# Deformable sampling: four corner taps by plain transfers, the TensorE pick on even tiles only, and taps that lend their slot

### What does this kernel compute?

```python
x = x + L0_conv(ln(x));  t = t + L0_ffn(ln(t))
x = x + L1_conv(ln(x));  t = t + L1_ffn(ln(t))
# L1_conv: G = 8 groups of 32 channels, K = 9 taps
v = (x @ v_w + v_b).reshape(b, h, w, G, C)
deform = (x @ qd_w + qd_b).reshape(b, h, w, G, K, 2)
scale = (x @ qs_w).reshape(b, h, w, G, K, 1) + dscale
deform = (deform + prior) * sigmoid(scale) * 6.0
weights = (x @ qw_w + qw_b).reshape(b, h, w, G, K)
px, py = ww + deform[..., 0], hh + deform[..., 1]
# four corners of floor(px), floor(py); a corner outside the image counts as 0
samp = sum over the 4 corners of v[b, yc, xc, g] * valid * bilinear weight
out = einsum('bhwgkc,bhwgk->bhwgc', samp, weights).reshape(b, h, w, G * C) @ out_w + out_b
```

### What was edited?

Three things are done in one diff. First, the table's rows now hold all 8 groups, with 33 (PAD) empty pixels ahead, and the 4 corner taps of the two nearest groups come by plain strided DMAs from SyncE, at fixed shifts of the tile (8 DMAs of 64 KB a tile). Their weights are moved to the shift that holds their row; where a tile has a pixel whose corner taps don't lie on these shifts, a bit is set and GpSimd gathers the four again. Second, TensorE's pick and VectorE's one-hot matrices are made for even tiles only; for odd tiles group 0 is fetched by 9 unconditional indirect DMAs into an extra ring slot. Third, in the five masked groups the taps stand in mirrored pairs, and where the first tap of a pair has no cover at a pixel, it takes over the row and the weight of the second, and the second gives up its cover. The preparation on VectorE gets the instructions for this (PREP_LINKS 24 to 34).

```diff
-TAP_ORDER = (0, 2, 6, 8, 1, 3, 5, 7, 4)
+TAP_ORDER = (0, 2, 6, 8, 3, 5, 1, 7, 4)
+GM = GD - GA
...
+PAD = SHIFTS[-1]
+SLOTS = 2 * GD + 1
+EXTRA = 2 * GD
+SEQUENCE = (*range(GD + 3), EXTRA, *range(GD + 3, 2 * GD))
...
+            def corner_blocks(b, parity, pairs):
+
+                if pairs[0] == 0:
+                    for n in range(VT):
+                        wait_alone(sp, p_tab[n], 16 * (T // VT) * (b + 1))
+                for i in range(2 * pairs[0], 2 * pairs[-1] + 2):
+                    for d in range(GA):
+                        slot = i % 2 * GD + d
+                        wait_alone(sp, g_free[slot], b * (T // 2) + i // 2 + 1)
+                        for r, shift in enumerate(SHIFTS):
+                            first = i * P + shift
+                            sp.dma_start(ring[:, slot, r, :],
+                                         tables[parity][first:first + P, (GP + d) * ROW:(GP + d + 1) * ROW]).then_inc(g_blocks[d + i % 2 * GA], 16)
...
-                        for d in range(GD):
-                            slot = s * GD + d
+                        for d in range(GD) if s == 0 else (0, 1, 2, GD, *range(3, GD)):
+                            slot = s * GD + d if d < GD else EXTRA
...
-                            always = KC if d < GA else 0
-                            for k in range(always):
-                                gather(k)
...
+                            if d == GD:
+                                for k in range(K):
+                                    gather(k)
+                                pool.reg_add(due[slot], due[slot], 16 * K)
+                                landed(SEQUENCE[SEQUENCE.index(slot) - LAG])
+                                continue
...
+                            if d < GA:
+                                with pool.If((word & 1) != 0):
+                                    wait_alone(pool, g_blocks[d + s * GA], 16 * KC * (use + 1))
+                                    pool.sem_inc(g_again, 1)
+                                    for k in range(KC):
+                                        gather(k)
...
-                            mm = sampled(bank(2 * (i % 2) + half)[:, q * GD * GC:(q + 1) * GD * GC],
-                                         XS16, i * P + SHIFTS[2 * half + q], GP * GC, V_COLS)
+                            mm = sampled(bank(2 * (i % 2) + half)[:, q * G * GC:(q + 1) * G * GC],
+                                         XS16, i * P + SHIFTS[2 * half + q], 0, V_COLS)
...
+                    for p in range(PARTS):
...
+                        for k in range(KP):
+                            for i in range(T):
+                                for part in range(2):
+                                    mm = nc.tensor.matmul(P_PICK[p][:, k * P:(k + 1) * P],
...
+                    for g in ORDER:
+                        summed(tile0, 0, g)
+
+                    tile = tile0 + 1
+                    wait_alone(pe, o_cp, 2 * tile0 + 1)
+                    for n, g in enumerate(ORDER):
+                        if g == 0:
+                            project(tile0, 0)
+                        summed(tile, 1, g)
...
+                corners = spots[:, :, :, 0:KC]
+                for j in range(KC):
+                    compared = V.tensor_tensor(same[j][:, :, :, 0:KC], corners,
+                                               around[:, :, :, j:j + 1].broadcast_to([P, T, GA, KC]), ALU.is_equal)
+                link(V.tensor_tensor(apart, around[:, :, :, :], corners, ALU.subtract))
+                for g in range(GA):
+                    found = V.tensor_reduce(out=regular[:, :, g], in_=same_all[:, :, :, g, 0:KC], op=ALU.add, axis=AX.XY)
+                link(found)
+                link(V.tensor_scalar(regular, regular, KC - 0.5, None, ALU.is_gt))
+                V.tensor_scalar(astray, regular, -1.0, 1.0, ALU.mult, ALU.add)
...
                 for j in range(KC):
-                    shifted = V.tensor_tensor(moved[j], near[:, :, :, KC:K, :],
-                                              same[j].unsqueeze(4).broadcast_to([P, T, GA, KL, 4]), ALU.mult)
+                    shifted = V.tensor_tensor(moved[j], near,
+                                              same[j].unsqueeze(4).broadcast_to([P, T, GA, K, 4]), ALU.mult)
...
+                link(V.tensor_scalar(uncovered, kept, 0.0, None, ALU.is_equal))
+                V.tensor_tensor(step, given_row, kept_row, ALU.subtract)
+                V.tensor_tensor(lent_cover, given, uncovered, ALU.mult)
+                for g in range(GM):
+                    lending = V.tensor_tensor(lent[:, :, g], by_weight[:, :, g, :, 1, :],
+                                              uncovered[:, :, g].unsqueeze(3).broadcast_to([P, T, 3, 4]), ALU.mult)
+                link(lending)
+                link(V.tensor_tensor(step, step, uncovered, ALU.mult))
+                V.tensor_tensor(kept_row, kept_row, step, ALU.add)
+                for g in range(GM):
+                    V.tensor_tensor(by_weight[:, :, g, :, 0, :], by_weight[:, :, g, :, 0, :], lent[:, :, g], ALU.add)
+                    lending = V.tensor_tensor(by_weight[:, :, g, :, 1, :], by_weight[:, :, g, :, 1, :], lent[:, :, g], ALU.subtract)
+                link(lending)
+                V.tensor_tensor(kept, kept, lent_cover, ALU.add)
+                V.tensor_tensor(given, given, lent_cover, ALU.subtract).then_inc(p_cov, 1)
...
-                            x = GP * tile + g
+                            x = pair_of(tile0)
...
-                        if not last:
-                            one_hot(tile + 1)
+                        if s == 1 and not last:
+                            one_hot(pair_of(tile0) + 1)
```

More of the change, by code:

```diff
@@ L94, in constants @@
     grid = np.stack([np.tile((p % WW)[:, None], (1, T)), p[:, None] // WW + (P // WW) * np.arange(T)[None, :]], 2)
-    goff = np.tile(np.repeat(np.arange(GD), K)[None, :], (P, 1))
+    goff = np.tile(np.repeat(np.arange(GP, G) + PAD * G, K)[None, :], (P, 1))
     pixel = np.arange(T)[None, :] * P + p[:, None]
@@ L209, in beside @@
                 f"p t ({' '.join(names)}) -> p t {' '.join(names)}", **{n: s for n, s in zip(names, shape)})
-        same = [beside(GA * KL * j, GA, KL) for j in range(KC)]
-        gain = beside(GA * KL * KC, GA, KC, 4)
-        moved = [beside(lo, GA, KL, 4) for lo in (144, 184, 224, 72)]
+        same = [beside(GA * K * j, GA, K) for j in range(KC)]
+        same_all = D[:, :, 0:GA * K * KC].rearrange("p t (j g k) -> p t j g k", j=KC, g=GA)
+        gain = beside(72, GA, KC, 4)
+        apart = beside(104, GA, KC)
+        spare = x0.rearrange("p t s l -> p t (s l)")
+        moved = [beside(lo, GA, K, 4) for lo in (144, 216)] + \
+            [spare[:, :, lo:lo + 72].rearrange("p t (a b c) -> p t a b c", a=GA, b=K) for lo in (0, 72)]
         rest = beside(130, GA, KL)
+        astray, regular = (D[:, :, lo:lo + GA] for lo in (140, 142))
         hat1, u1 = pos, sg
+        uncovered, step = beside(144, GM, 3), beside(160, GM, 3)
+        lent, lent_cover = beside(176, GM, 3, 4), beside(240, GM, 3)
         XX = two(T, 2 * C)
@@ L226, in build @@
         ex, wts, top, den = two(T, E), two(T, E), two(T), two(T)
-        vt = [two(GD, 4, GC), two(GD, 4, GC)]
+        shared = two(G * ROW)
+        rows16 = shared[:, 0:PARTS * PCOLS // 2].bitcast(F16).rearrange("p (a n) -> p a n", a=PARTS)
+        vt = [shared.rearrange("p (g q c) -> p g q c", g=G, q=4), two(G, 4, GC)]
         for buffer in (gt_eq, XX.rearrange("p t c -> p (t c)")):
-            vt.append(buffer[:, 0:GD * ROW].rearrange("p (g q c) -> p g q c", g=GD, q=4))
+            vt.append(buffer[:, 0:G * ROW].rearrange("p (g q c) -> p g q c", g=G, q=4))
         w4 = two(2 * T, S, 4)
-        idx = two(2 * T, GD * K, dt=U32)
-        istage = two(2, GD * K, dt=U32)
+        idx = two(2 * T, IDX_COLS, dt=U16)
+        istage = two(2, IDX_COLS, dt=U32)
         idx16 = two(2 * T, GP * K, dt=F16)
-        istage16 = two(2, 2 * 16, dt=F16)
-        ring = two(2 * GD, K, ROW)
+        istage16 = two(2 * 16, dt=F16)
+        ring = two(SLOTS, K, ROW)
         onehot = two(T, PARTS * PCOLS, dt=F16)
-        rows16 = two(PARTS, PCOLS, dt=F16)
         tab16 = two(2, GP, T, ROW, dt=F16)
@@ L337, in build @@
         out_rows = out.rearrange("b (t r) w c -> (r w) b t c", t=T)
-        table_rows_of = [t.rearrange("n p (g r) -> (n p g) r", g=GD) for t in tables]
+        table_rows_of = [t.rearrange("n (g r) -> (n g) r", g=G) for t in tables]
         LOADS = 2 + 5
@@ L377, in _ @@
             table_rows(0, 0)
[L378 to L384, removed]
+            sp.wait_ge(p_pad, 32)
+            corner_blocks(0, 0, (0, 1, 2, 3))
+            table_rows(1, 1)
+            with sp.Fori(0, B // 2 - 1) as n:
+                for later in range(2):
+                    b = 2 * n + 1 + later
+                    corner_blocks(b, 1 - later, (0, 1))
+                    result(b - 1)
```

(107 more changed lines are left out.)

63 lines of the change are left out of this document (36 added, 27 removed).

### What does the profiler show before the change?

How to read it: one execution, slowest core, us unless ns; L and a number is a source line. 1 busy time by engine, 2 the same in 40 slices (tenths; PEclk the granted TensorE clock), 3 DMA queues, 4 the chain that set the end, 5 groups by cost and what they waited for, 6 DMA issues and landing times.

```text
span 2933.2 us, 69824 instructions
## 1 busy us (share of the span) xinstructions
PE 2308.8 (79%) x21314; PEld 1757.2 (60%) x21314; DVE 2023.3 (69%) x3571; ACT 891.6 (30%) x1404; POOL 1685.6 (57%) x1539
## 2 busy tenths in 40 slices
PE   3756597367969896989698969896989698969867
PEld 2433243266657666766676766676667566756746
DVE  6999606644777667766876786678667866696545
ACT  1323004201423332343233324332433243323122
POOL 0000002177767776777677767766777677756772
PEclk9877798677989998999899989998999899989978
DMA  5100120112121212221212221222222212311210
GB/s 113 43 29 29 33 72 0 57 46 49 48 88 46 53 47 91 48 53 45 92 49 51 54 85 46 52 67 65 50 51 81 63 48 52 92 44 41 48 48 18
DMA packets 81316, 160.19 MB, mean 55 GB/s; under 512 B 41663, under 2 KB 46189, under 8 KB 78685
## 3 DMA queue, kind: packets, MB, share of 16 engines
q0 software_dynamic: 49056, 99.65, 13.8%
q1 hardware_dynamic: 22592, 50.90, 4.9%
q10 hardware_dynamic: 9134, 3.81, 0.7%
HBM read 122.80 MB, written 31.46 MB: 53 GB/s over the span
## 4 chain that ended last, share of the span: by engine, by line
PE 56%; DVE 20%; issue 14%; ACT 3%; POOL 3%; POOLq 2%; DMA 1%; DVEq 1%; ACTq 0%; SPq 0%
PE psum L666 15%; PE psum L683 14%; PE psum L560 7%; PE psum L544 5%; PE psum L506 4%; PE psum L647 4%; POOL arena L421 3%; PE psum L531 2%; PE psum L569 2%; PE psum L532 1%; PE psum L525 1%; ACT arena L857 1%; POOLq L433 1%; ACT arena L852 1%; PE psum L636 1%
## 5 line engine op out<-in xcount | busy, mean ns | idle before, releaser
L421 POOL DMA_INDIRECT arena<-corner_table,arena x1519 | 1664.8, 1096 | 719.0 <-issue 569.9
L1342 DVE TENSOR_TENSOR arena<-arena 128x1152 f32<-128x1152 f32 x448 | 582.5, 1354 | 150.6 <-POOLq L406 108.8
L666 PE MATMUL psum<-ident,arena 128*128 128x128 f32 x4608 | 587.0, 283 | 75.8 <-DVE arena L1342 74.4
L683 PE MATMUL psum<-arena 128*128 128x128 f16 x9216 | 545.0, 222 | 61.6 <-issue 53.7
L666 PEld LDWEIGHTS psum<-ident,arena 128*128 128x128 f32 x4608 | 529.0, 147 | 97.8 <-issue 96.9
L683 PEld LDWEIGHTS psum<-arena 128*128 128x128 f16 x9216 | 537.5, 99 | 71.3 <-issue 70.7
L852 ACT ACTIVATE arena<-psum,biasT,w1scale 128x512 f32<-128x512 f32 x512 | 355.3, 781 | 41.5 <-PE psum L544 40.1
L896 ACT ACTIVATE arena<-psum 128x384 f16<-128x384 f32 x192 | 94.1, 490 | 869.9 <-PE psum L636 831.7
L394 POOL MEMSET arena<- 128x16128 f32 x1 | 13.6, 13552 | 477.1 <-DVE scaling L1397 477.1
L560 PE MATMUL psum<-arena,w 128*64 128x512 f32 x1024 | 248.0, 605 | 0.0
L1315 DVE TENSOR_SCALAR arena<-arena,pixel 128x1152 f16<-128x1152 f16 x512 | 225.4, 515 | 3.5 <-ACT arena L896 3.5
(11 more groups left out here) (225 smaller groups left out, 2863.9 us busy)
## 6 DMA issues: line engine op xcount, KB each, us to landing
corner_table<-arena SPq DMA_DIRECT2D x64, 448.0 KB
arena<-corner_table,arena POOLq DMA_INDIRECT x1519
arena<-c_dft SPq DMA_DIRECT2D x16, 1024.0 KB, 4.8
arena<-L_ffn_W ACTq DMA_DIRECT2D x4, 512.0 KB
out_dram<-X SPq DMA_DIRECT2D x8, 256.0 KB
w<-L_ffn_W ACTq DMA_DIRECT2D x2, 512.0 KB
arena<-c_taps SPq DMA_DIRECT2D x1, 392.0 KB
wout<-L_conv_out_w ACTq DMA_DIRECT2D x4, 64.0 KB
```

Of the source, the lines that this page charges most:

```text
L421: pool.indirect_dma_start(out=ring[:, slot, k, :], out_offset=None, in_=table_rows_of[parity], in_offset=bass.IndirectOffsetOnAxis(ap=ista ...
L666: mm = nc.tensor.matmul(P_TA[g // 4][:, g % 4 * P:(g % 4 + 1) * P], prod[:, slot, k, :], ident[:, :], start=(k == 0), stop=(k == K - 1), i ...
L683: mm = nc.tensor.matmul(P_PICK[p][:, k * P:(k + 1) * P], onehot[:, i, p * PCOLS + k * P:p * PCOLS + (k + 1) * P], tab16[:, part, g, i, :], ...
L1342: V.tensor_tensor(prod[:, slot].rearrange("p k (q c) -> p (k q) c", q=4), ring[:, place].rearrange("p k (q c) -> p (k q) c", q=4), weights ...
```

### How long did it take before?

| | us |
|---|---|
| median of 3 runs (lowest to highest) | 2938.25 (2935.93 to 2943.0) |
| the profiled execution, its own time | 2935.0 |
| span of its trace | 2933.2 |
| PE busy | 2308.8 (79%) |
| DVE busy | 2023.3 (69%) |
| ACT busy | 891.6 (30%) |
| POOL busy | 1685.6 (57%) |
| chain that ended last, by engine | PE 56%; DVE 20%; issue 14%; ACT 3%; POOL 3%; POOLq 2% |
| chain, by line | L666 (sums) 15%; L683 (pick) 14%; L421 (gather) 3% |
| POOL L421 indirect DMAs | x1519 |

### What did the forecast say?

TensorE was taken to pace the pairs, GpSimd close behind and alone at the start. From 2938: less 241 (pairs) and 60 (ends), plus 95 (preparation) and 13 (late gathers), gives 2745 us, range 2675 to 2830.

### What happened to the run time?

Faster: a run takes 0.56% less time than it did.

| | before | after |
|---|---|---|
| median, us (lowest to highest) | 2940.52 (2933.45 to 2945.08) | 2923.28 (2917.09 to 2927.53) |
| runs | 6 | 6 |
| profiled execution, us | 2935.0 | 2927.53 |
| span of its trace, us | 2933.2 | 2925.8 |

The ratio is 0.9944, 95% interval 0.9926 to 0.9962: faster by 0.6%. The forecast was 2745 us (2675 to 2830).

A forecast was written before the change was run, and what follows sets the result against it.

The forecast's parts named there:

- A pair takes 30 us instead of 38.6, and there are 28 such pairs.: Pairs outside the GpSimd-bound stretches: one TensorE pick of 8.2 us less, 28 x 8.6 = 241 us saved.
- GpSimd has room for a shorter image, with 225 us of gathers.: GpSimd in each image: 155 gathers at 1.45 us, 225 us, still under the shorter image.
- late gathers were priced at 13: Closer pairs: 13 us added to the sum of 2732 us for gathers that arrive late.
- The start and the last pairs fall by 60 us.: Both ends of the run, where GpSimd paces: each loses about a fifth of 145 us, 60 us together.
- The preparation costs 12 us an image more.: Serial preparation on VectorE, TensorE idle: longer reduces and multiplies, some 40 small instructions; 95 us in all.
- About 1200 gathers, perhaps 100 of them saved by lending.: GpSimd's gathers, from 1519: 512 corner taps fewer, 288 more for group 0 on odd tiles, perhaps 100 fewer by lending.
- The strongest way to the other side: Corner taps stray in most tiles, nothing lent: 1807 gathers hold GpSimd 2530 us behind a start at 575: 3100 us.

### Why was the prediction wrong: one pick less counted for half of the pairs only?

**The main cause.** Taking the pick of the odd tile out frees 8.2 us of TensorE a pair, but only two pairs in four turned it into time. An image is cut here at the mask, the copy into `needed` that lets GpSimd begin it. From the mask to the end of the second pair a steady image fell from 160.3 to 146.9 us, and from there to the next mask it rose from 130.2 to 144.1 us: a gain of 13.4 us against a loss of 14.0. Over the whole run these make 17.5 us of loss, and the last image gained 24.4: the traced spans differ by 7.4 us, the medians by 0.6%. In the second stretch VectorE paced. In the third and the fourth pair its normalizations between the two tiles, which the second pick had covered, came onto the path and used up what the pick had freed: in one steady image TensorE stood 7.0 us for them in the third pair and 5.4 us in the fourth. The preparation of the next image (VectorE's positions, weights and cover, for which TensorE waits) got 10.3 us longer, and that is most of the 14.0.

Point by point:

- **A pair takes 30 us instead of 38.6, and there are 28 such pairs.** This is the step that failed: it put the saving at 241 us, and the 28 pairs, less the longer preparation, brought 90. The size was nearly right where nothing but multiplies stands in the pair: the first pair fell from 38.7 to 31.1 us. The second fell from 40.0 to 33.8. The third went from 38.8 to 40.0, and the fourth, less its longer preparation, didn't move. One pair was costed without VectorE's other work and multiplied. The trace before shows it: in the third pair VectorE was busy 36.2 of 38.8 us, so with 4.1 us of one-hot matrix taken off, 32.1 us of its work were left, more than the 30 us that the pair was to take. The gain from a steady image's pairs was 7.6 + 6.2 - 1.2 = 12.6 us (the fourth pair's difference counts as preparation), not 4 x 8.6 = 34.4.
- **Shown by putting the pick back.** With 144 useless matmuls again in the third and fourth pairs of the first seven images, in the place of the old pick, the kernel took 2919.9 us against 2923.3: in those pairs the pick cost nothing that shows. The third pair was even 1.4 us shorter, with TensorE's clock at 1.00 all through it.
- **The clock, a cost that the sum lacked.** TensorE stood 6.99 us in the third pair while VectorE normalized; the granted clock was 0.65 on average in the 8.3 us behind it (1.00 throughout the same pair before), 0.50 in the first 4.5 us of them, which is the level of 1.2 GHz. Nine matmuls that took 1.15 us took 2.15, 2.13, then 1.76. The Trainium skill, "TensorE: Matmul & The Clock Gate", section "What's actually happening", states that the array's clock is halved to 1.2 GHz when the engine has been idle; the trace agrees, with 2.15 against 1.15 us.
- **GpSimd has room for a shorter image, with 225 us of gathers.** True as an average, wrong as an argument: the gathers may begin only at the mask and must be there by the end of the second pair. In the changed kernel VectorE waited for them only in three of images 1 to 7 (9.5 us in all; late gathers were priced at 13), but there was no room behind that. When VectorE added the even tile's projection at the end of the pair instead of amid the odd tile, the first pair fell by 2.2 us in most images but the whole kernel by only 7 us, as the second pair then waited for gathers (33.8 to 39.6 us). With the 9 gathers of group 0 on odd tiles left out as well it was 42 us faster than with those gathers left out alone. With the corner taps gathered by GpSimd again (508 gathers more) the stretch from the mask rose from 146.9 to 172.9 us and the kernel took 3176 us: without the plain transfers the rest of the change would be a loss of 236 us.
- **The start and the last pairs fall by 60 us.** They gave about a third of it. At the start the stretch from the mask to the end of the second pair fell from 154.1 to 141.9 us, but the mask came 12 us later, so that the pair ended at 728.0 us, as before (728.3). Late in the run, from the end of the last image's first pair to the end of its third, 136.3 us became 127.1. There were fewer gathers, but more pauses, as these windows of the second pair at the start show, before, then after (length; busy us and count, POOL last; clock):

```profile
661.00:728.70 67.70, 47.91 (x488) 45.09 (x485) 30.79 (x44) 7.24 (x13) 52.12 (x48) 0.80 0.20 48
```

```profile
664.00:728.50 64.50, 41.58 (x335) 38.61 (x333) 27.28 (x33) 6.04 (x10) 42.32 (x39) 0.74 0.22 58
```

  Nine gathers less took 9.8 us off GpSimd's busy time and 3.2 us off the window. The price of 1.45 us for each gather was an average of the stretch and too high for one gather more or less: in the stretch from the first mask, 18 gathers left out took 16.6 us off (0.92 each) and 32 gathers more added 34.5 (1.08 each). What exactly the pauses are wasn't isolated.
- **The preparation costs 12 us an image more.** Nearly right: 10.3 us, 82 in all against 95 named.
- **About 1200 gathers, perhaps 100 of them saved by lending.** The sum was close (1238); the share of the lending was not. With the lending undone there were 1299 gathers, so it saved 61, and that kernel took 2886.4 us: the lending costs 37 us of serial preparation and gives nothing back where GpSimd isn't the last. It is the one part of the three that these runs show to be a plain loss. The strongest way to the other side that was named, corner taps that stray in most tiles, came to 4 gathers in the whole run.

Ledger of the traced spans: the stretches from the end of a second pair to the next mask 7 x 14.0 = +97.8 us; those from a mask to the end of the second pair 6 x 13.4 = -80.3; the last image's mask to its first pair's end -8.3; from there to its third pair's end -9.2; its last pair -6.9; the time up to the first second pair and behind the last pair -0.5. Sum -7.4 us, as the spans differ (2933.2 and 2925.8).

What stays open: no run takes the normalizations out from between the tiles, so that they set the third and fourth pairs is read from the waits and from the pick that was put back; how much the halved clock costs by itself, since the pick that was put back filled the idle time and kept the clock up at once (1.4 us less in the third pair, nothing in the fourth); the 1.9 us more between the third and the fourth pair; and the cause of GpSimd's pauses.

### What carries over to other kernels?

A pipeline stage that repeats is not one stage: cost each of its places in the schedule, with all that the other engines do there. Before taking work off the pacing engine, look in each window at the second one; where it is 93% busy as VectorE was here (36.2 of 38.8 us), removing the first engine's work can give little, and here gave nothing. Slack as a sum over an image says nothing about a transfer that may start only at one point and is wanted at another.

### What did the runs show of the hardware?

- Matmuls that nobody needs kept TensorE's clock at 1.00 and cost no time: the third pair took 38.6 us with 144 of them and 40.0 without.
- A gather of 128 rows of 512 B held GpSimd for 0.95 us in the median and 1.07 us on average (1238 gathers of the changed kernel), mostly with 0.30 us to the next. But at the changes of tile and of pair there are pauses, as in this order of time of the changed kernel (start, us, what, idle before):

```profile
657.52 1.14 POOL L466 DMA_INDIRECT arena<-corner_table,arena  x1 [7.39 <-issue]
...
661.23 0.95 POOL L466 DMA_INDIRECT arena<-corner_table,arena  x1 [0.30 <-issue]
```

  Such pauses, of 3.6 us at the change of tile and about 7 us at the change of pair, stand all over the changed kernel's trace: 65 gaps between two gathers are over 3 us there, and 18 in the kernel before. Where two ring slots in a row have nothing to gather, the code waits for the landing of gathers that it has only just issued (LAG = 2 slots back), which would explain them; this was argued from the code, not tried.
